# An LSTM over a context: one recurrence of 32 batches, or two of 16

## Chip, cores and metric

The kernel runs on one core of a Trainium2 chip. The metric is the device time of one execution in microseconds (us), the median of several runs. The engines of a core are TensorE (PE; its weight loads are shown apart, as PEld), VectorE (DVE), ScalarE (ACT), GpSimd (POOL) and SyncE (SP). Each works through a queue of its own in order, and they wait for each other on semaphores.

## The reference

Four levels of a small Perceiver, each with a cross attention, a self attention and a feed-forward part. The change concerns the cross attention of level 2, an LSTM with attention over 257 context rows in every one of its 32 steps:

```python
def attend(h):
    q = h @ Wq.T
    scores = jnp.einsum('bc,bsc->bs', q, context)
    alpha = jax.nn.softmax(scores, axis=-1)
    ctx = jnp.einsum('bs,bsc->bc', alpha, context)
    return jnp.tanh(jnp.concatenate([ctx, h], axis=-1) @ Wout.T + b_out)

def step(carry, x_t):
    h, c, attn = carry
    inp = jnp.concatenate([x_t, attn], axis=-1)
    gates = inp @ W_ih.T + b_ih + h @ W_hh.T + b_hh
    i, f, g, o = jnp.split(gates, 4, axis=-1)
    c = jax.nn.sigmoid(f) * c + jax.nn.sigmoid(i) * jnp.tanh(g)
    h = jax.nn.sigmoid(o) * jnp.tanh(c)
    out = attn_out = attend(h)
    return ((h, c, attn_out), out)
```

There are 32 batches, hidden size and context width are 128, all in fp32.

## The kernel before

`context_lstm` has three blocks. The first prepares what does not depend on the state: the context multiplied by Wq (`keysT`) and by the context part of Wout (`rows`, and `lastrow` for the 257th row), and the gates of x for all steps (`gx`). The second is the recurrence, 32 steps written out. The third turns the outputs and adds them to X.

In the recurrence the state lies with the 128 hidden units on the partitions and the batches in columns. A step, with t counting steps:

- Gates: `gates_of_x` (the identity times `gx`, L1851), `gates_of` with `w_h` and h, and with `w_a` and the last output (both in the helper `by_columns`, L1847). `by_columns` cuts the weights into four 32-column pieces that go to the four column tiles of the array. A matmul in fp32 is two pairs of weight load and matmul instruction. Two PSUM banks for the gates alternate.
- ACT takes the tanh of all gates (L1932; sigmoids are made of tanh by scaling). DVE makes the cell c (L1971 to L1974) and the output gate spread over batch columns (L1977), ACT the tanh of c (L1935), DVE `hbd` (L1984), in which each batch has its own group of 8 columns with h in one of them and zero in the others, and h itself (L1988).
- `score` (L1861): batch by batch, the 8 columns against that batch's keys, 257 columns wide, four batches at once in the four column tiles. The rows of 8 batches add up in one bank. The batches are split in two halves x = 0, 1 (by their place i in a group of 8), with a bank of scores each.
- Softmax: DVE takes the maximum (`top`, L1960), ACT the exponentials with their sum (L1938), PE turns them (`turn_probs`, two transposes, L1867), and DVE spreads the turned probabilities to own columns (L1955).
- `weigh` (L1873): the spread probabilities against `rows`, 128 columns wide, in two chunks of keys; both halves add to the same bank CTX. DVE adds the last context row (L2008, `cx`).
- Output: `w_o` times h and `cx` times `share` (one over the sum, L1967) in bank OUT, then a tanh on ACT (L1941) and a copy into `outs` (L1944). This output is needed by the next step's gates.

PE's queue in a step is: `w_a` gates; `gates_of_x` of the next step; one filler matmul of 512 columns (L1888), whose result is not used; scores of half 0; scores of half 1 but for its last; `turn_probs` of half 0; the last scores; 24 of the 32 weighing products of half 0 (each is a pair of instructions); `turn_probs` of half 1; the rest of the weighing; w_o and `w_h` products; the output product; more `w_h`. So the weighing of both halves ends before the context sum, the output, the gates and the cell of the step begin, and the scores of the next step begin behind these.

`head_start` is a block of its own that raises semaphores once.

Of the kernel before, what the change touches and what calls it, by code (L numbers as in the profile page):

```python
# [20 lines left out]
ALU = mybir.AluOpType  # L21
ACT = mybir.ActivationFunctionType
AX = mybir.AxisListType

P = 128
D = 128
# [1683 lines left out]
def context_lstm(env, X, zT, ctxT):  # L1710
# [13 lines left out]
    GATES, CTX, OUT = (0, 7), 5, 6  # L1724
    TURNED, SCORES = (1, 2), (3, 4)
    HALF = 4
    with ExitStack() as s:
        keysT = env.sb(s, "scored_ctxT", [P, BATCH, KEYS])
        rows = env.sb(s, "projected_ctx", [P, BATCH, 2, D])
        lastrow = env.sb(s, "projected_ctx_last", [P, D])  # L1730
        gx = env.sb(s, "gates_of_x", [P, SEQ + 1, 4, BATCH])
# [5 lines left out]
        attn = env.sb(s, "attn", [P, BATCH])  # L1737
        h2 = env.sb(s, "h2", [P, BATCH])
        c2 = env.sb(s, "c2", [P, BATCH])
        gt = env.sb(s, "gates_tanh", [P, 4, BATCH])  # L1740
        u = env.sb(s, "in_part", [P, BATCH])
        f = env.sb(s, "kept_part", [P, BATCH])
        tc = env.sb(s, "tanh_c", [P, BATCH])
        gate_spread = env.sb(s, "out_gate_spread", [P, 4, 8, 8])
        hbd = env.sb(s, "h_spread", [P, 4, 8, 8])
# [4 lines left out]
        pT = [env.sb(s, f"probsT_spread{x}", [P, 2, 4, HALF, 8]) for x in range(2)]  # L1750
        share = env.sb(s, "inv_of_row", [P, 4, 8])
        in_half = [env.sb(s, f"row_in_half{x}", [P, 1]) for x in range(2)]
        last_prob = [env.sb(s, f"last_prob{x}", [P, 1]) for x in range(2)]
        cx = env.sb(s, "ctx_sum", [P, D])
# [5 lines left out]

        head_start(env, [S["attn_ready"]])
        with nc.Block() as block:
            @block.vector
            def _(dve):
# [7 lines left out]
                nc.vector.tensor_scalar(gb[:, 0:3], gb[:, 0:3], 0.5, None, ALU.mult).then_inc(S["weights_ready"], 1)  # L1772
                for x in range(2):
                    of_half = batch_of_row.rearrange("p (j i) -> p j i", i=8)[:, :, HALF * x:HALF * (x + 1)]
                    nc.vector.tensor_reduce(in_half[x][:, :], of_half, AX.XY, ALU.add)
                nc.vector.memset(attn[:, :], 0.0)
                nc.vector.memset(h2[:, :], 0.0)
                nc.vector.memset(c2[:, :], 0.0)
                nc.vector.memset(gx[:, SEQ, :, :], 0.0)
# [3 lines left out]
                nc.vector.memset(PS[:, CTX, :], 0.0)  # L1783
# [7 lines left out]
                nc.vector.tensor_copy(lastrow[:, :], PS[:, CTX, 0:D])  # L1791

            @block.tensor
            def _(pe):
# [13 lines left out]
                for j in range(4):  # L1808
                    last = nc.tensor.matmul(PS[32 * j:32 * j + 8, CTX, 0:D], ctxT[:, 8 * j:8 * j + 8, KEYS - 1],
                                            w("oc"), start=True, stop=True)  # L1810
# [28 lines left out]

        with nc.Block() as block:  # L1840
            @block.tensor
            def _(pe):
# [7 lines left out]
                def gates_of_x(t, bank):  # L1850
                    nc.tensor.matmul(PS[:, bank, 0:4 * BATCH], ident,  # L1851
                                     gx[:, bass.ds(t, 1), :, :].rearrange("p o g b -> p (o g b)"),
                                     start=True, stop=False)

                def gates_of(weights, state, i, bank, last=False):
                    return by_columns(bank, slice(i * BATCH, (i + 1) * BATCH), weights[:, i * P:(i + 1) * P],
                                      state[:, :], False, last)

                def score(x, i):
                    for j in range(4):  # L1860
                        last = nc.tensor.matmul(PS[32 * j:32 * j + 8, SCORES[x], 0:KEYS], hbd[:, j, HALF * x + i, :],  # L1861
                                                keysT[:, 8 * j + HALF * x + i, :], start=i == 0, stop=i == HALF - 1)
                    return last

                def turn_probs(x):
                    for c in range(2):
                        last = nc.tensor.transpose(PS[:, TURNED[x], c * P:(c + 1) * P],  # L1867
                                                   probs[x][:, c * P:(c + 1) * P], ident)
                    return last

                def weigh(x, c, i):
                    for j in range(4):
                        last = nc.tensor.matmul(PS[32 * j:32 * j + 8, CTX, 0:D], pT[x][:, c, j, i, :],  # L1873
                                                rows[:, 8 * j + HALF * x + i, c, :],
                                                start=x + i + c == 0, stop=x * c * i == HALF - 1)
                    return last

                gates_of_x(0, GATES[0])
                for i in range(4):
                    gates_of(w_h, h2, i, GATES[0])  # L1880
                for t, (now, then) in enumerate((GATES, GATES[::-1]) * (SEQ // 2)):
                    pe.wait_ge(S["attn_ready"], FIRST + t)
                    for i in range(4):
                        last = gates_of(w_a, attn, i, now, last=i == 3)
# [17 lines left out]
                    for i in range(HALF):  # L1902
                        weigh(0, 0, i)
# [333 lines left out]
```

## Time and profile before

| | us |
|---|---|
| median of 3 runs | 1428.67 (1428.07 to 1428.69) |
| the profiled execution | 1432.49 |
| its span, first to last instruction | 1430.7 |
| PE busy in it | 1242.8 (87%) |
| DVE busy | 736.5 (51%) |
| ACT busy | 473.9 (33%) |
| the loop of 32 steps in it | about 632 to 1002 |

Busy is the time in which at least one instruction of an engine is in flight. Matmuls are pipelined and their ends are modelled and a matmul's duration is not the time that it adds. In a timeline a row gives the start, the time from the first start to the last end, the engine, the source line, the operation, what it writes and reads, shapes and count; in brackets the idle time of the engine before it and what ended that.

### The profile page before, as it was taken

The page shows a single profiled execution, that of the slowest core. Times are in us where ns is not written, and L with a number is a line of the kernel's source. Part 1 is how long each engine was busy: PE and PEld are TensorE (multiplying, and loading weights), DVE is VectorE, ACT ScalarE, POOL GpSimd, SP SyncE. Part 2 cuts the span into 40 slices and gives each one's busy share as a digit, 9 for nine tenths or more (in the row PEclk, how much of TensorE's full clock was granted, in tenths as well). Part 3 has the DMA queues.
Part 4 walks back from the last instruction along what each step waited for, and adds up shares of the span by engine and source line. Part 5 has one row for each costly group of instructions (what it writes and reads, how often), then busy time and mean ns, then how long its engine had stood idle before and what let it go on. Part 6 is the DMA issues. An engine that isn't in the chain of part 4 may idle for free. (4 is left out here: it accounts for less than half of the span.)

```text
span 1430.7 us, 42890 instructions
## 1 busy us (share of the span) xinstructions
PE 1242.8 (87%) x18299; PEld 875.4 (61%) x18299; DVE 736.5 (51%) x2213; ACT 473.9 (33%) x1242; POOL 130.4 (9%) x218
## 2 busy tenths in 40 slices
PE   6999777999878899799999999999868799977888
PEld 3777345777535799665555555555445477744566
DVE  3777556999765555523333333333556412156533
ACT  2444323666432233241111111111325043424233
POOL 2221001111110143200000000000000000000000
PEclk8999778999977899999999999999888799997899
DMA  6000000000000223000000000000110011000011
GB/s 278 1 2 1 1 2 1 2 2 2 2 1 2 61 87 88 1 1 3 3 4 3 3 3 3 4 3 3 51 55 19 30 31 42 17 0 2 2 37 37
DMA packets 7956, 31.90 MB, mean 22 GB/s; under 512 B 883, under 2 KB 2931, under 8 KB 7444
## 3 DMA queue, kind: packets, MB, share of 16 engines
q1 hardware_dynamic: 7786, 29.41, 6.0%
q8 instruction: 134, 2.20, 0.7%
q14 instruction: 36, 0.29, 0.1%
HBM read 28.88 MB, written 0.53 MB: 21 GB/s over the span
## 5 line engine op out<-in xcount | busy, mean ns | idle before, releaser
L1861 PE MATMUL banks<-scored_ctxT,h_spread 128*8 128x257 f32 x2048 | 124.4, 383 | 13.5 <-DVE h_spread L1984 13.5
L1873 PE MATMUL banks<-projected_ctx,probsT_spread 128*8 128x128 f32 x4096 | 124.3, 273 | 0.0
L1873 PEld LDWEIGHTS banks<-projected_ctx,probsT_spread 128*8 128x8 f32 x4096 | 102.0, 89 | 19.9 <-DVE probsT_spread L1955 10.7
L845 ACT ACTIVATE probs<-banks,minus_top 128x257 f32<-128x257 f32 x192 | 88.9, 474 | 75.9 <-DVE minus_top L874 75.9
L1519 DVE SCALAR_TENSOR_TENSOR acc<-banks,gate_col,acc 128x128 f32<-128x128 f32 x128 | 44.9, 351 | 129.1 <-PE banks L1480 123.7
L1495 ACT ACTIVATE hidden<-banks,expert 128x512 f32<-128x512 f32 x96 | 66.0, 687 | 123.6 <-PE banks L1468 123.2
L295 POOL TENSOR_TENSOR rstd<-var_eps,constants 128x4 f32<-128x4 f32 x32 | 32.7, 1021 | 784.7 <-DVE var_eps L283 784.7
L1861 PEld LDWEIGHTS banks<-scored_ctxT,h_spread 128*8 128x8 f32 x2048 | 50.0, 90 | 88.2 <-DVE h_spread L1984 40.7
L1480 PEld LDWEIGHTS banks<-expert,hidden 128*128 128x128 f32 x768 | 88.3, 192 | 7.7 <-issue 7.7
L1468 PE MATMUL banks<-zT,expert 128*128 128x512 f32 x192 | 89.0, 615 | 3.3 <-DVE acc L1510 3.3
L1480 PE MATMUL banks<-expert,hidden 128*128 128x128 f32 x768 | 88.3, 275 | 0.0
L238 PE MATMUL banks<-constants 128*128 128x512 f32 x52 | 46.8, 1052 | 46.4 <-PEq L272 13.3
L792 PE MATMUL banks<-constants,probs 128*86 128x128 f32 x576 | 77.2, 276 | 4.6 <-ACT probs L845 4.6
L1938 ACT ACTIVATE probs<-banks,minus_top 128x257 f32<-128x257 f32 x64 | 30.6, 478 | 147.5 <-DVE minus_top L1960 147.5
L874 DVE TENSOR_REDUCE minus_top<-banks 128x2 f32<-128x514 f32 x96 | 63.6, 690 | 21.7 <-PE banks L783 21.7
L792 PEld LDWEIGHTS banks<-constants,probs 128*86 128x86 f32 x576 | 63.8, 123 | 6.8 <-ACT probs L845 6.7
L879 DVE COPY probsT<-banks 86x384 f32<-86x384 f32 x128 | 65.1, 543 | 2.3 <-PE banks L792 2.2
L1955 DVE TENSOR_TENSOR probsT_spread<-banks,constants 128x128 f32<-128x128 f32 x128 | 31.3, 287 | 64.3 <-PE banks L1867 64.3
L1468 PEld LDWEIGHTS banks<-zT,expert 128*128 128x128 f32 x192 | 36.7, 198 | 44.5 <-issue 44.5
L244 PE MATMUL banks<-constants,same_place 128*128 128x512 bf16 x172 | 53.7, 473 | 11.4 <-PEq L272 6.7
L801 PE MATMUL banks<-probsT,v 86*32 86x128 f32 (+1 forms) x1152 | 56.8, 282 | 3.2 <-ACT probsT L851 1.3
L783 PE MATMUL banks<-kT,q_spread 32*128 32x257 f32 (+1 forms) x384 | 47.0, 437 | 14.0 <-DVE X L910 7.7
(321 smaller groups left out, 2244.1 us busy)
## 6 DMA issues: line engine op xcount, KB each, us to landing
expert<-L1f_experts_dram SPq DMA_DIRECT2D x16, 514.0 KB, 3.5
ctx_rows<-ctx_rows_dram SPq DMA_DIRECT2D x1, 4128.0 KB
ctxT<-ctxT_dram SPq DMA_DIRECT2D x1, 4112.0 KB, 14.5
expert<-L2f_experts_dram SPq DMA_DIRECT2D x8, 514.0 KB, 3.5
weights<-weights_dram SPq DMA_DIRECT2D x1, 3809.0 KB, 23.1
expert<-L3f_experts_dram SPq DMA_DIRECT2D x8, 257.0 KB, 2.7
constants<-constants_dram SPq DMA_DIRECT2D x1, 530.0 KB, 5.1
X<-x_dram SPq DMA_DIRECT2D x1, 512.0 KB, 4.2
```

What stands on the lines that cost most here:

```text
L244: env.nc.tensor.matmul(env.bank(bank), env.same_place[:, :], env.C[:, 0:BANK // 2].bitcast(BF16), start=True, stop=True)
L783: last = nc.tensor.matmul(PS[:, bank_of(k, c), 0:KEYS], qbd[k % 2][row(c), :, :], kT[k % 2][row(c), :], start=True, stop=True)
L792: last = nc.tensor.transpose(PS[0:KCH, bank_of(k, c), i * P:(i + 1) * P], probs[k % 2][:, c, i * KCH:(i + 1) * KCH], ident)
L801: last = nc.tensor.matmul(PS[row(c), bank_of(k, SUMS), 0:P], v[k % 2][:, i, row(c)], probsT[k % 2][:, c, i, :], start=i == 0, stop=i == 2)
L845: nc.scalar.activation(probs[k % 2][:, c, 0:KEYS], PS[:, bank_of(k, c), 0:KEYS], ACT.Exp, bias=ntop[k % 2][:, c:c + 1], accum_out=total[k ...
L874: nc.vector.tensor_reduce(ntop[k % 2][:, c:c + 2], PS[:, bank_of(k, c):bank_of(k, c) + 2, 0:KEYS], AX.X, ALU.max, negate=True).then_inc(S[ ...
L879: nc.vector.tensor_copy(probsT[k % 2][:, c, :, :], PS[0:KCH, bank_of(k, c), 0:3 * P].rearrange("p (i r) -> p i r", r=P)).then_inc(S["dve_p ...
L1468: nc.tensor.matmul(PS[:, u % 4, :], wt[x][:, f * P:(f + 1) * P], zT[:, half * BANK:(half + 1) * BANK], start=True, stop=True).then_inc(S[" ...
L1480: last = nc.tensor.matmul(PS[:, 4 + t % 4, 0:D], h[x][:, f, t * P:(t + 1) * P], wt[x][:, hidden + f * D:hidden + (f + 1) * D], start=f == ...
L1495: nc.scalar.activation(h[x][:, f, half * BANK:(half + 1) * BANK], PS[:, u % 4, :], func, bias=wt[x][:, hidden + n_f * D + f:hidden + n_f * ...
L1861: last = nc.tensor.matmul(PS[32 * j:32 * j + 8, SCORES[x], 0:KEYS], hbd[:, j, HALF * x + i, :], keysT[:, 8 * j + HALF * x + i, :], start=i ...
L1873: last = nc.tensor.matmul(PS[32 * j:32 * j + 8, CTX, 0:D], pT[x][:, c, j, i, :], rows[:, 8 * j + HALF * x + i, c, :], start=x + i + c == 0 ...
```

## The change

The 32 batches become two recurrences of 16, the halves x = 0, 1 that the scores were already split into. Each half has its own gates bank, scores bank, CTX bank and own tiles for h, c, gates, spread, probabilities, context sum and share; columns of 32 become 16, groups of 8 become 4. So the gates and output products are issued once per half, with 16 columns each. `turn_probs` becomes an ordinary product by `turner`, a 0/1 matrix that puts the probabilities into their own columns at once (64 columns), so that DVE's spreading is a plain copy. ACT writes the outputs straight into `outs`, and the gates read them there with a stride. In the first step no `w_a` product is issued. The filler shrinks to 256 columns and moves behind the output of half 1. `head_start` and its block are dropped. The order on PE, ACT and DVE is written anew; output and gates of half 0 stand among the weighing of half 1.

```diff
-    GATES, CTX, OUT = (0, 7), 5, 6
-    TURNED, SCORES = (1, 2), (3, 4)
+    GATES, CTX, SCORES, OUT, TURNED = (0, 7), (5, 1), (3, 4), 6, 2
+    HALF, OWN = 4, BATCH // 2
-        head_start(env, [S["attn_ready"]])
...
+                nc.vector.tensor_tensor(turner[:, :, :, :], row_of.unsqueeze(3).broadcast_to([P, 4, HALF, HALF]),
+                                        mine[:, :, :, :], ALU.mult)
...
+        def nth(t, x):
+            return 2 * t + x + 1
...
+                def gates_of(weights, state, x, stop):
+                    for i in range(4):
+                        last = by_columns(GATES[x], slice(i * OWN, (i + 1) * OWN), weights[:, i * P:(i + 1) * P], state,
+                                          False, stop and i == 3)
+                    return last
+                def of_hidden(t, x):
+                    pe.wait_ge(S["h_ready"], nth(t, x))
+                    by_columns(OUT, slice(x * OWN, (x + 1) * OWN), w_o[:, :], h2[x][:, :], True, False)
+                    if t + 1 < SEQ:
+                        gates_of_x(t + 1, x)
+                        gates_of(w_h, h2[x][:, :], x, False)
+                def out(t, x):
+                    pe.wait_ge(S["cx_ready"], nth(t, x))
+                    by_columns(OUT, slice(x * OWN, (x + 1) * OWN), cx[x][:, :],
+                               share[x][:, :, :].rearrange("p j i -> p (j i)"), False, True
+                               ).then_inc(S["out_done"], 1)
+                def gates_of_attn(t, x):
+                    pe.wait_ge(S["attn_ready"], nth(t - 1, x))
+                    if t < SEQ:
+                        gates_of(w_a, outs_by_half[:, :, x, :, t - 1], x, True).then_inc(S["gates_done"], 1)
+                def turn_probs(t, x):
+                    pe.wait_ge(S["exped"], nth(t, x))
+                    for c in range(2):
+                        last = nc.tensor.matmul(PS[:, TURNED, c * 4 * OWN:(c + 1) * 4 * OWN],
+                                                probs[x][:, c * P:(c + 1) * P],
+                                                turner[:, :, :, :].rearrange("p j i m -> p (j i m)"), start=True, stop=True)
+                    last.then_inc(S["turned"], 1)
...
+                for t in range(SEQ):
+                    pe.wait_ge(S["h_spread"], nth(t, 0))
+                    for i in range(HALF):
+                        last = score(0, i)
+                    last.then_inc(S["scored"], 1)
+                    pe.wait_ge(S["h_spread"], nth(t, 1))
+                    for i in range(HALF - 1):
+                        score(1, i)
+                    turn_probs(t, 0)
+                    score(1, HALF - 1).then_inc(S["scored"], 1)
+                    of_hidden(t, 0)
+                    pe.wait_ge(S["pT_ready"], nth(t, 0))
+                    for n in range(5):
+                        weigh(0, n)
+                    turn_probs(t, 1)
+                    for n in range(5, 2 * HALF):
+                        last = weigh(0, n)
+                    last.then_inc(S["summed"], 1)
+                    pe.wait_ge(S["pT_ready"], nth(t, 1))
+                    for n in range(4):
+                        weigh(1, n)
+                    out(t, 0)
+                    for n in range(4, 7):
+                        weigh(1, n)
+                    gates_of_attn(t + 1, 0)
+                    weigh(1, 7).then_inc(S["summed"], 1)
+                    of_hidden(t, 1)
+                    out(t, 1)
+                    nc.tensor.matmul(PS[:, TURNED, 0:2 * P], ident, zT[:, 0:2 * P], start=True, stop=True)
+                    gates_of_attn(t + 1, 1)
```

ACT's order:

```diff
+                for t in range(SEQ):
+                    exp(t, 0)
+                    exp(t, 1)
+                    out(t, 0)
+                    gates(t + 1, 0)
+                    cell(t + 1, 0)
+                    out(t, 1)
+                    gates(t + 1, 1)
+                    cell(t + 1, 1)
```

and DVE's:

```diff
+                for t in range(SEQ):
+                    cell(t, 1)
+                    hidden(t, 1)
+                    top(t, 0)
+                    turned(t, 0)
+                    top(t, 1)
+                    shares(0)
+                    turned(t, 1)
+                    shares(1)
+                    ctx_sum(t, 0)
+                    cell(t + 1, 0)
+                    ctx_sum(t, 1)
+                    hidden(t + 1, 0)
```

On DVE `cell` is the wait for the gates' tanh and the four operations up to `gate_spread`; `hidden` is the wait for the tanh of c, `hbd` and h; `turned` is the copy of the turned probabilities, `ctx_sum` the context sum. `weigh(x, n)` issues four products, `score(x, i)` as well.

## Rows read from the trace of the kernel before

**Rows 1.** Stretch of the loop: length, busy us of PE, PEld, DVE, ACT, POOL; clock; DMA.
```profile
632.00:996.00 364.00, 332.99 (x8813) 209.83 (x8798) 138.51 (x630) 69.82 (x253) 0.00 (x0) 1.00 0.01 3
```

**Rows 2.** Timeline of one step up to its last weighing.
```profile
704.27 3.24 PE L1861 MATMUL banks<-scored_ctxT,h_spread 128*8 128x257 f32 x56 [0.43 <-DVE h_spread L1984]
...
707.44 0.44 PE L1867 MATMUL banks<-constants,probs 128*128 128x128 f32 x2
...
707.81 0.62 PE L1861 MATMUL banks<-scored_ctxT,h_spread 128*8 128x257 f32 x8
707.92 0.49 DVE L1955 TENSOR_TENSOR probsT_spread<-banks,constants 128x128 f32<-128x128 f32 x2 [1.23 <-PE banks L1867]
...
708.27 1.50 PE L1873 MATMUL banks<-projected_ctx,probsT_spread 128*8 128x128 f32 x48
708.50 0.43 DVE L1960 TENSOR_REDUCE minus_top<-banks 128x1 f32<-128x257 f32 x1
...
709.69 0.44 PE L1867 MATMUL banks<-constants,probs 128*128 128x128 f32 x2
...
710.06 2.39 PE L1873 MATMUL banks<-projected_ctx,probsT_spread 128*8 128x128 f32 x80
```

**Rows 3.** Timeline, the rest of that step and the next scores.
```profile
712.16 0.24 PEld L1847 LDWEIGHTS banks<-h,w_out_hidden 128*32 128x32 f32 x8
712.27 0.24 PE L1847 MATMUL banks<-h,w_out_hidden 128*32 128x32 f32 x8
...
712.52 0.35 DVE L2008 SCALAR_TENSOR_TENSOR ctx_sum<-projected_ctx_last,last_prob,banks 128x128 f32<-128x128 f32 x1 [1.35 <-PE banks L1873]
...
712.92 0.27 PE L1847 MATMUL banks<-inv_of_row,ctx_sum 128*32 128x32 f32 x8 [0.35 <-DVE ctx_sum L2008]
...
713.00 0.37 PE L1847 MATMUL banks<-h,w_hidden 128*32 128x32 f32 x24
713.26 0.29 ACT L1941 ACTIVATE attn<-banks,weights 128x32 f32<-128x32 f32 x1 [3.73 <-PE banks L1847]
...
713.60 0.46 PE L1847 MATMUL banks<-attn,w_attn 128*32 128x32 f32 x32 [0.22 <-ACT attn L1941]
...
713.98 0.30 PEld L1851 LDWEIGHTS banks<-gates_of_x,constants 128*128 128x128 f32 x2
...
714.13 0.28 ACT L1932 ACTIVATE gates_tanh<-banks 128x128 f32<-128x128 f32 x1 [0.27 <-PE banks L1847]
...
714.31 1.02 PE L1888 MATMUL banks<-zT,constants 128*128 128x512 f32 x2
714.44 0.19 DVE L1971 SCALAR_TENSOR_TENSOR in_part<-gates_tanh 128x32 f32<-128x32 f32 x1 [1.57 <-ACT gates_tanh L1932]
...
714.92 0.42 DVE L1977 SCALAR_TENSOR_TENSOR out_gate_spread<-gates_tanh,constants 128x256 f32<-128x256 f32 x1
715.04 0.23 ACT L1935 ACTIVATE tanh_c<-c 128x32 f32<-128x32 f32 x1 [0.63 <-DVE c L1974]
715.41 0.49 DVE L1984 TENSOR_TENSOR h_spread<-out_gate_spread,tanh_c 128x128 f32<-128x128 f32 x2
...
715.76 3.23 PE L1861 MATMUL banks<-scored_ctxT,h_spread 128*8 128x257 f32 x56 [0.42 <-DVE h_spread L1984]
```

**Rows 4.** Waits in the recurrence (us in total, times, longest us).
```profile
ACT attn L1941 <- PE banks L1847: 119.3, 32, 3.7
```

**Rows 5.** Timeline elsewhere: streams of 128-wide loads; a COPY by form.
```profile
456.92 1.86 PEld L1322 LDWEIGHTS banks<-weights,zT 128*128 128x128 f32 x16 [1.28 <-issue]
...
1269.29 1.75 PEld L1018 LDWEIGHTS banks<-weights,qT 128*128 128x128 f32 x15 [0.24 <-issue]
...
L1666 DVE COPY slots_out<-banks 128x128 f32<-128x128 f32 x16 | 4.7, 292 | 29.4 <-PE banks L1600 29.4
```

**Rows 6.** Timeline at the start of the first block.
```profile
592.46 0.59 ACT L319 COPY zT<-banks 128x512 f32<-128x512 f32 x1 [0.50 <-PE banks L306]
593.65 0.73 PEld L1799 LDWEIGHTS banks<-ctxT,weights 128*128 128x128 f32 x4 [1.42 <-issue]
```

More of the change, by code:

```diff
@@ L1807, in _ @@
                     last.then_inc(S["rows_done"], 1)
-                for j in range(4):
-                    last = nc.tensor.matmul(PS[32 * j:32 * j + 8, CTX, 0:D], ctxT[:, 8 * j:8 * j + 8, KEYS - 1],
-                                            w("oc"), start=True, stop=True)
+                for x in range(2):
+                    for j in range(4):
+                        b = 8 * j + HALF * x
+                        last = nc.tensor.matmul(PS[32 * j:32 * j + HALF, CTX[0], x * D:(x + 1) * D],
+                                                ctxT[:, b:b + HALF, KEYS - 1], w("oc"), start=True, stop=True)
                 last.then_inc(S["rows_done"], 1)
@@ L1878, in _ @@
[L1878 to L1884, printed above, removed]
-                    last.then_inc(S["gates_done"], 1)
-                    gates_of_x(t + 1, then)
-                    nc.tensor.matmul(PS[:, TURNED[0], :], ident, zT[:, 0:BANK],
-                                     start=True, stop=True)
-                    pe.wait_ge(S["h_spread"], t * 2 + 1)
+                        last = nc.tensor.matmul(PS[:, TURNED, c * 4 * OWN:(c + 1) * 4 * OWN],
+                                                probs[x][:, c * P:(c + 1) * P],
+                                                turner[:, :, :, :].rearrange("p j i m -> p (j i m)"), start=True, stop=True)
@@ new lines, in turn_probs, with weigh @@
+                    last.then_inc(S["turned"], 1)
+                def weigh(x, n):
+                    c, i = n // HALF, n % HALF
+                    for j in range(4):
+                        last = nc.tensor.matmul(PS[32 * j:32 * j + HALF, CTX[x], 0:D], pT[x][:, c, j, i, :],
+                                                rows[:, 8 * j + HALF * x + i, c, :], start=n == 0, stop=n == 2 * HALF - 1)
+                    return last
+                for x in range(2):
+                    gates_of_x(0, x)
+                    gates_of(w_h, h2[x][:, :], x, True).then_inc(S["gates_done"], 1)
@@ new lines, in shares, with ctx_sum @@
+                    nc.vector.tensor_scalar(share[x][:, :, :], row_of, inv[x][:, :], None, ALU.mult)
+                def ctx_sum(t, x):
+                    dve.wait_ge(S["summed"], nth(t, x))
+                    nc.vector.scalar_tensor_tensor(cx[x][:, :], lastrow[x][:, :], probs[x][:, KEYS - 1:KEYS],
+                                                   PS[:, CTX[x], 0:D], ALU.mult, ALU.add).then_inc(S["cx_ready"], 1)
+                nc.vector.memset(PS[:, CTX[1], :], 0.0)
+                cell(0, 0)
```

215 lines of the change are left out of this document (80 added, 135 removed).

## The prediction

> **What bounds the kernel now.** I looked for the stage first. The clock view says that TensorE runs at 1.00 of its 2.4 GHz level all through the recurrence and that 632 to 996 us hold 333 us of PE time [rows 1]. That looks like a PE-bound stage, but busy counts the tails of pipelined matmuls and the filler of L1888 with its 1.02 us a step [rows 3], so it hides a serial part.
>
> The timeline of one step tells it better. Time zero is the first score matmul (704.27). Up to the last weighing PE never waits for long: scores to 707.44, transposes to 707.81, last scores to 708.26, weighing, transposes at 709.69, weighing to 712.16 [rows 2]: 7.9 us, some 7 of them the two bulk products. Then comes a chain in which one engine works at a time: context sum 712.52, its product 712.92, tanh 713.26, gates 713.60, their tanh 714.13, cell 714.44, tanh of the cell 715.04, spread 715.41, scores 715.76 [rows 3]. One period is 715.76 - 704.27 = 11.49 us. The waits agree: ACT sits 119.3 us in 32 waits for the output product, most of each while PE weighs, and the longest is 3.7 us, as their mean (119.3/32), so the steps are alike [rows 4].
>
> The change puts the tail of half 0 under the weighing of half 1. So the question is what the doubled small PE work costs, and which waits are left.
>
> **Prices.** A burst of narrow products (32 columns, 32-wide weights): 8 of them span 0.24 us and 24 span 0.37, so 16 more cost 0.13 us, 8 ns each [rows 3]. After the change as many are issued per half, with 16 columns. Bounds: no dearer than now, and no cheaper than what the columns give back. A score of 257 columns costs 55 ns (56 in 3.08 us, 707.44 less the switch below), a weighing of 128 costs 27.3 (below) [rows 2], 0.21 ns a column, so 16 columns fewer are 3.4 ns and a narrow product 4.6. I take 8 ns: where 128-wide loads feed matmuls of few columns, 16 loads take 1.86 us for 16 columns and 15 take 1.75 us for one column, 0.111 us each [rows 5], so the load sets the pace, and these loads stay 32 wide. So 32 narrow products cost 0.25 us, 8 cost 0.06. The Trainium skill (TensorEngine Tiling, Instruction Overhead) says that a matmul of one column takes as long as one of 60, and warns against tiling a dimension that is already small; the one-column stream agrees, and by that rule halving the columns gives nothing back (11.83 us a step below), by columns alone it would be 11.47.
>
> A change between 32-wide tiles and the full array: the 48 weighings from 708.27 are through at 709.58, at 27.3 ns each, and the transposes' load is at 709.69 [rows 2]. I take 0.09 us for the switch, as the first products of a run start a little slower.
>
> The probabilities' turn: now two transposes, 0.37 us until the next scores load [rows 2]. The change makes it two ordinary fp32 products by `turner`, four load and matmul pairs of 64 columns. Bounds: the same 0.37, or two more loads at 0.11, 0.58. I take 0.58, by the pace of 128-wide loads. The Trainium skill (Perfetto Trace Analysis, Transposes) says to use a transpose and not a standard matmul for this; at the transposes' price kept, the step would be 11.41 us.
>
> `gates_of_x` moves from the idle tail between two blocks of narrow products: two switches in the stream, 0.09 in, and its two loads as the transposes' two, 0.37, out included. With 8 products of w_o and 32 of w_h one `of_hidden` is 0.06 + 0.09 + 0.37 + 0.25 = 0.77 us.
>
> **PE's queue after the change**, from the first score of a step:
>
> - scores and the switch, as now: 3.17. Turn 0: 3.75. Last scores, 0.45 as now: 4.20. `of_hidden` 0: 4.97.
> - weighing of half 0: a stretch of 80 runs from 710.06 to the next load at 712.16 and its stream to 712.27 [rows 2, 3], 27.3 ns each. 40 of them: 6.06. Switch and turn 1: 6.73. 24 more: 7.39.
> - weighing of half 1: 32, 8.26; `out` 0, 8.32; 24, 8.98. Here half 0's gates (w_a) are due.
>
> What PE would wait for on the way is there, in places barely. Turn 0 reaches DVE 0.48 + 0.21 after its start; a COPY of 128 columns takes 0.29 [rows 5]: ready at 4.2 for 4.97. The second top starts 0.69 after its scores, as now (707.81 to 708.50 [rows 2]), at 4.44, and its exponentials are there at most 1.19 later (708.50 to 709.69 [rows 2]), 5.6 for 6.15. Turn 1's copy is ready at 7.2 for 7.39. Context sum 0 starts 0.25 after the last weighing of half 0 and PE has it 0.40 later (712.27, 712.52, 712.92 [rows 3]): 8.04 for 8.26. The output of half 0 takes 0.34 to ACT and 0.34 back [rows 3]: 8.94 for 8.98.
>
> - w_a of half 0 to 9.23, the last 8 weighings to 9.45, `of_hidden` 1 to 10.22. Now `out` 1 waits for context sum 1.
> - That sum is DVE work, and DVE's order has `cell(t+1, 0)` before it. It could start at 9.7, but cell 0 is queued ahead and waits for the tanh of the gates issued at 8.98. As now, gates to tanh are 0.53, tanh to DVE 0.31, DVE's first to `gate_spread` 0.48 [rows 3]; I take 0.06 off for half the columns and add 0.11 for the spread of 64 elements (two of 128 span 0.49 [rows 3], so one holds DVE for some 0.2, and half as many elements for half of it). So context sum 1 starts at 10.35 and PE has it 0.40 later, at 10.75: PE stands 0.53 us.
> - `out` 1 with its start to 10.86, the filler of 256 columns at half of 1.02 [rows 3] with two switches, 11.55. The output of half 1 is back at 10.75 + 0.68 = 11.43, so the filler ends the wait, by 0.12. w_a of half 1 takes 0.28 as after a wait now (713.60 to 713.98 [rows 3], less the switch): 11.83. The next scores of half 0 follow at once, since `hidden(t+1, 0)` comes right behind context sum 1 and is ready by 11.1.
> - The scores of half 1 need its spread when those of half 0 are through, 32/56 of 3.08 = 1.76 into the next step. With the distances of the tail [rows 3], each a few hundredths shorter for half the columns: gates 11.55, tanh 12.06, cell 12.33, tanh of the cell 12.91, spread 13.24, PE 13.53, which is 1.70. In time by 0.06.
>
> The period becomes 11.83 us against 11.49: 0.34 us longer, times 32 is 10.9 us. The tail of half 0 is indeed hidden, but 11.3 of the 11.83 us are PE work, where now it is 7.9 up to the last weighing and under 1 us of products that something waits for behind it.
>
> **Outside the steps.** The block of `head_start` goes: the gap there is 592.46 + 0.59 to 593.65, 0.60 us [rows 6], for it and for the change of block that stays. Between nothing and 0.6, I take the half, -0.3. The first step has no w_a, -0.3; the last has its second half behind the first, +0.3. Four more products and a second copy of the last context rows lie beside the gates of x, nothing. Sum: 10.9 - 0.3 = +10.6 us. The profiled execution took 1432.49 us (span 1430.7) and so goes to 1443.1; the median of the runs, 3.8 us lower, goes from 1428.67 to **1439**. Its own range is 1433 to 1446 (0.2 us a step either way, mainly columns and DVE spacing).
>
> **Rivals.** *Narrow products go by their columns.* 4.6 ns each takes 0.11 off each of three bursts of 32 on the path and 0.03 off w_o and `out`: 11.47, no change, 1428. For it: the stream is no shorter than the load now, so the row does not part the two. Against it: the few-column rows. Chance 0.14.
>
> *Loads hide everywhere* (the other side): PE pulls loads ahead, so that the turns also go by columns, below the transposes' price. That takes 0.42 more for the turns and some for gates_of_x: 11.0, 32 x 0.49 less, 1413. It decides faster from a period under 11.40. Against it: 0.111 us a load for one column [rows 5], in a stream with nothing else to do. Chance 0.10.
>
> *Half 1 comes late.* The slack of 0.04 us before w_a of half 0 and of 0.06 before the scores of half 1 is less than my working is good for; both waits sit in PE's queue, and everything behind them moves too. 0.3 us late is 12.13 us a step, 1449. For it: two chains now share DVE and ACT, and each has its drains. Chance 0.16.
>
> **How the numbers follow.** The forecast has 0.60. The range goes from the first rival's 1428 to 1449 and leaves out the second and some of the third. Faster or slower by 0.2% is about 2.9 us, 0.09 us a step, and that is about what a measurement here can tell. Slower: the forecast nearly whole and the third rival, 0.75. Same: 0.15. Faster: 0.10.
>
> **What would show it.** Period of the context sums: 11.8. PE's wait for context sum 1 of some 0.5 us a step, with `cell` of half 0 right ahead of it on DVE; no wait at w_a of half 0. Turn: 0.58 us for four products instead of 0.37 for two. Bursts of 32 at 0.25 us. I am wrong if PE reaches w_a of half 0 much before 9.0, if narrow products run at half price, or if the clock falls below 1.00, which nothing here suggests: PE's stand of 0.53 us is near the 0.42 that now ends every step at 715.76 [rows 3].

## The result and the profile after

The changed kernel takes 1450.6 us (median of four runs, 1445.97 to 1452.22) against 1428.68 for the kernel before (1428.07 to 1429.1): a ratio of 1.0149, interval 1.0124 to 1.0173. It is slower, as forecast, but by 21.9 us where 10.6 were forecast, and 1.6 us beyond the top of the range, 1449. The profiled execution took 1449.45 us with a span of 1447.7.

First the stretch of the loop, beside [rows 1]:

```profile
632.00:996.00 364.00, 355.14 (x10972) 263.45 (x10972) 133.09 (x664) 78.90 (x302) 0.00 (x0) 1.00 0.02 4
```

The clock is 1.00 as before, so no part of the loss in the loop is the clock's. (In every run the lower level stands there only around the start of the first step, for 3 to 7 us.) PE's busy time goes from 333 to 355 us of 364: with its tails and its filler counted, PE work all but fills the loop, as the working of the prediction had it.

Then one step of the timeline. Its first score, of line L1886, starts at 731.93. The names of the tiles tell which of [rows 2, 3] a row answers to; only `turner` stands in place of the transposes' `constants`, and `outs` in place of `attn`.

```profile
735.13 0.66 PE L1893 MATMUL banks<-turner,probs 128*128 128x64 f32 x4
...
735.72 0.62 PE L1886 MATMUL banks<-scored_ctxT,h_spread 128*4 128x257 f32 x8
...
736.15 0.23 PE L1851 MATMUL banks<-h,w_out_hidden 128*32 128x16 f32 x8
...
736.31 0.43 PE L1862 MATMUL banks<-gates_of_x,constants 128*128 128x64 f32 x2
...
736.68 0.45 PE L1851 MATMUL banks<-h,w_hidden 128*32 128x16 f32 x32
...
736.95 1.28 PE L1901 MATMUL banks<-projected_ctx,probsT_spread 128*4 128x128 f32 x40
...
738.16 0.66 PE L1893 MATMUL banks<-turner,probs 128*128 128x64 f32 x4
...
738.75 1.71 PE L1901 MATMUL banks<-projected_ctx,probsT_spread 128*4 128x128 f32 x56
...
740.28 0.23 PE L1851 MATMUL banks<-inv_of_row,ctx_sum 128*32 128x16 f32 x8
...
740.60 0.29 ACT L1961 ACTIVATE outs<-banks,weights 128x16 f32<-128x16 f32 x1 [3.17 <-PE banks L1851]
...
740.99 0.54 PE L1851 MATMUL banks<-outs,w_attn 128*32 128x16 f32 x32
...
741.34 0.41 PE L1901 MATMUL banks<-projected_ctx,probsT_spread 128*4 128x128 f32 x8
...
741.60 0.22 ACT L1946 ACTIVATE gates_tanh<-banks 128x64 f32<-128x64 f32 x1 [0.72 <-PE banks L1851]
...
741.86 0.18 DVE L1984 SCALAR_TENSOR_TENSOR in_part<-gates_tanh 128x16 f32<-128x16 f32 x1 [1.85 <-ACT gates_tanh L1946]
...
742.10 0.45 PE L1851 MATMUL banks<-h,w_hidden 128*32 128x16 f32 x32
...
742.29 0.22 DVE L1989 SCALAR_TENSOR_TENSOR out_gate_spread<-gates_tanh,own_column 128x64 f32<-128x64 f32 x1
...
742.42 0.34 DVE L2021 SCALAR_TENSOR_TENSOR ctx_sum<-projected_ctx_last,probs,banks 128x128 f32<-128x128 f32 x1
...
742.82 0.25 PE L1851 MATMUL banks<-inv_of_row,ctx_sum 128*32 128x16 f32 x8 [0.28 <-DVE ctx_sum L2021]
...
743.00 0.17 DVE L2001 SCALAR_TENSOR_TENSOR h<-gates_tanh,tanh_c 128x16 f32<-128x16 f32 x1
743.00 0.30 PEld L1938 LDWEIGHTS banks<-zT,constants 128*128 128x128 f32 x2
743.00 0.70 PE L1938 MATMUL banks<-zT,constants 128*128 128x256 f32 x2
743.14 0.29 ACT L1961 ACTIVATE outs<-banks,weights 128x16 f32<-128x16 f32 x1 [0.52 <-PE banks L1851]
743.63 0.43 PEld L1851 LDWEIGHTS banks<-outs,w_attn 128*32 128x32 f32 x32 [0.33 <-ACT outs L1961]
743.63 0.56 PE L1851 MATMUL banks<-outs,w_attn 128*32 128x16 f32 x32
...
743.99 0.82 PE L1886 MATMUL banks<-scored_ctxT,h_spread 128*4 128x257 f32 x9
```

The next step's scores start at 743.99, so this period is 12.06 us, where 11.83 was forecast. Measured from 731.93, with the forecast in brackets: turn of half 0 at 3.20 [3.17], weighing of half 0 at 5.02 [4.97], turn of half 1 at 6.23 [6.15], output product of half 0 at 8.35 [8.26], w_a of half 0 at 9.06 [8.98], the last weighing at 9.41 [9.23], context sum of half 1 at 10.49 [10.35], its product at 10.89 [10.75], w_a of half 1 at 11.70 [11.55]. The forecast runs along within 0.09 us for nine microseconds; then 0.10 is lost in the burst of w_a of half 0 (0.35 us from 740.99 to 741.34, where 0.25 was forecast), and 0.08 in that of half 1 (0.36 us from 743.63 to 743.99, where 0.28 was forecast).

Over the whole loop the period of the context sums of half 0 has a median of 12.04 and a mean of 12.08 us (before: 11.49 and 11.51). The stage of the recurrence, from the layer norm ahead of it to the one behind it, takes 437.9 us:

```profile
586.42 0.87 DVE L277 BATCH_NORM_STATS2 stats<-X 128x6 f32<-128x128 f32 x4 [0.38 <-PEq L1702]
...
1024.37 0.87 DVE L277 BATCH_NORM_STATS2 stats<-X 128x6 f32<-128x128 f32 x4 [1.58 <-PEq L206]
```

In the kernel before these two stand 419.1 us apart:

```profile
586.73 0.87 DVE L277 BATCH_NORM_STATS2 stats<-X 128x6 f32<-128x128 f32 x4 [0.37 <-PEq L1702]
...
1005.83 0.87 DVE L277 BATCH_NORM_STATS2 stats<-X 128x6 f32<-128x128 f32 x4 [1.57 <-PEq L206]
```

So 18.8 us are lost in this stage, of which 32 x 0.572 = 18.3 in the steps. I use the stage's length below beside the medians of whole runs, because the stages that the change does not touch moved as well: the one behind the recurrence took 61.2 us in the first profile and 58.5 in this one, and 52.2 to 59.6 in those of the experiments. Its granted clock moved with it: 0.81 at 61.2 us, 0.84 at 59.6, 0.88 at 58.5, 0.97 at 52.2. All stages but that of the recurrence took 1011.6 us of the span in the first profile, 1009.8 in this one, and 1003.0 to 1020.7 in the others. So a whole run can differ by more than one of the edits below is worth, with no difference in the recurrence.

### The profile page after: what moved, and what is told of

It is laid out like the page before. It is cut to its first block and busy times, and to the rows that moved or that the text cites. A ratio compares the mean times of both kernels' runs of the same rounds, so it can differ in the third digit from the quotient of the medians.

```text
span 1447.7 us, 48330 instructions
## 1 busy us (share of the span) xinstructions
PE 1281.3 (89%) x20959; PEld 940.4 (65%) x20959; DVE 737.6 (51%) x2279; ACT 486.0 (34%) x1306; POOL 130.5 (9%) x218
## 5 line engine op out<-in xcount | busy, mean ns | idle before, releaser
L1901 PE MATMUL banks<-projected_ctx,probsT_spread 128*4 128x128 f32 x4096 | 132.0, 273 | 0.0
L1886 PE MATMUL banks<-scored_ctxT,h_spread 128*4 128x257 f32 x2048 | 126.2, 384 | 0.7 <-DVE h_spread L1998 0.7
L1901 PEld LDWEIGHTS banks<-projected_ctx,probsT_spread 128*4 128x4 f32 x4096 | 100.6, 87 | 3.6
L1886 PEld LDWEIGHTS banks<-scored_ctxT,h_spread 128*4 128x4 f32 x2048 | 54.1, 88 | 43.7 <-DVE h_spread L1998 4.7
L2011 DVE COPY probsT_spread<-banks 128x128 f32<-128x128 f32 x64 | 18.7, 292 | 98.5 <-PE banks L1893 98.5
L1984 DVE SCALAR_TENSOR_TENSOR in_part<-gates_tanh 128x16 f32<-128x16 f32 x64 | 11.2, 175 | 100.0 <-ACT gates_tanh L1946 100.0
```

Of the source, the lines that this page charges most:

```text
L1886: last = nc.tensor.matmul(PS[32 * j:32 * j + HALF, SCORES[x], 0:KEYS], hbd[x][:, j, i, :], keysT[:, 8 * j + HALF * x + i, :], start=i == 0 ...
L1901: last = nc.tensor.matmul(PS[32 * j:32 * j + HALF, CTX[x], 0:D], pT[x][:, c, j, i, :], rows[:, 8 * j + HALF * x + i, c, :], start=n == 0, ...
```

## The experiments

Theory after the first look: (A) w_a's products read the outputs with a stride of 128 bytes, which the products of w_h don't do, and that is the missing 0.2 us a step. Rival (B): narrow products are slower than priced among the weighing, or DVE and ACT come late. Beside it the terms of the forecast are tested one by one. A ratio compares a run with the kernel before in the same set of runs (medians 1430.27, 1428.6 and 1428.75 us). The groups of products of the changed kernel over the whole loop (count, busy us, mean ns of one):

```profile
L1893 PE MATMUL banks<-turner,probs 128*128 128x64 f32 x256 | 42.1, 287 | 0.0
L1851 PE MATMUL banks<-outs,w_attn 128*32 128x16 f32 x1984 | 34.4, 218 | 0.2 <-issue 0.2
...
L1851 PE MATMUL banks<-h,w_hidden 128*32 128x16 f32 x2048 | 29.4, 185 | 0.9 <-issue 0.7
```

w_a and w_h have the same shapes and the same helper, and differ by 33 ns in the mean.

**The kernel before again.** No edit.

> The kernel before, unchanged, for a second profile. Between the two profiles the loop grew by 19.9 us (first score to last context sum 365.7 and 385.6), yet the spans grew by 17.0 and the medians of the runs by 21.9. Theory: what differs lies outside the loop and changes from run to run, so this profile shows the same 11.49 us a step and a time near 1428.7, with the 3.8 us that the first profiled run had above its median in other stages. Rival: profiling itself adds 3.8 us; then this profiled run is near 1432.5 again.

Measured: 1429.48 us, step 11.48, stage 419.0. The loop repeats itself to 0.01 us a step, and the profile's time is near the median this time, so the 3.8 us that the first profile had above the median lay in other stages. This is one run.

**Outputs stored step by step.** `outs` becomes [hidden, step, half, batch], so that ACT writes and w_a reads 16 neighbours; the last block turns the outputs batch by batch in place of it, with 32 narrow products instead of 8 transposes.

```diff
-        outs = env.sb(s, "outs", [P, BATCH, SEQ])
+        outs = env.sb(s, "outs", [P, SEQ, 2, OWN])
...
-                        gates_of(w_a, outs_by_half[:, :, x, :, t - 1], x, True)
+                        gates_of(w_a, outs[:, t - 1, x, :], x, True)
```

> The changed kernel with the outputs kept by step and half, so that the 16 columns that the w_a gates read lie side by side (in the change they lie 128 bytes apart); the last block turns them batch by batch, some 1 us more, once. Theory: the read with a stride makes a w_a burst of 32 last 0.35 us where the w_h bursts take 0.25, on the path twice a step; with columns side by side both take 0.25, a step 11.84 us instead of 12.04, 32 x 0.2 less 1 = 5.4 us faster than the changed kernel, near 1445. Rival: the w_a bursts are slow because each starts behind a wait with an empty queue; then they stay at 0.35 and the time is 1 us longer.

The same groups in this run, and the burst of half 1 in one step:

```profile
L1850 PE MATMUL banks<-h,w_hidden 128*32 128x16 f32 x2048 | 29.0, 185 | 0.4 <-issue 0.4
L1850 PE MATMUL banks<-outs,w_attn 128*32 128x16 f32 x1984 | 28.4, 185 | 0.0
```

```profile
743.81 0.45 PE L1850 MATMUL banks<-outs,w_attn 128*32 128x16 f32 x32
...
744.08 1.25 PE L1885 MATMUL banks<-scored_ctxT,h_spread 128*4 128x257 f32 x17
```

w_a is now w_h's equal, 185 ns, and the burst lasts 0.27 us to the next scores instead of 0.36. (B) and the expectation's rival fall with that. The step falls from 12.04 to 11.85, near the forecast's 11.83; the stage from 437.9 to 431.9. The whole run does not show it (1450.75 us; ratio 1.0124 to before, 1.0087 to 1.0161): the stages outside the recurrence took 1020.7 us in its profile, 10.9 more than in that of the changed kernel. (A) is shown for the step; that it makes the whole run faster is not.

**The context sum of half 1 ahead of the cell of half 0 on DVE.**

```diff
                     ctx_sum(t, 0)
+                    ctx_sum(t, 1)
                     cell(t + 1, 0)
-                    ctx_sum(t, 1)
```

> The changed kernel with DVE's order turned at one place: context sum of half 1 ahead of the cell of half 0. Theory: PE's wait before the output of half 1 (0.48 us in the trace, context sum 1 starts 0.6 us after its last weighing is through) is DVE's order, nothing else; with the sum first, PE goes from the w_h burst straight to the output, 0.46 us a step less, 11.58, 14.7 us faster than the changed kernel, near 1436. Rival: the cell of half 0, now 0.2 us later, is what the next scores then wait for, and the step stays above 11.9.

The context sum of half 1 and the `out` of half 1 that waits for it, in one step:

```profile
740.90 0.35 DVE L2021 SCALAR_TENSOR_TENSOR ctx_sum<-projected_ctx_last,probs,banks 128x128 f32<-128x128 f32 x1 [1.81 <-PE banks L1901]
741.17 0.17 DVE L1984 SCALAR_TENSOR_TENSOR in_part<-gates_tanh 128x16 f32<-128x16 f32 x1
...
741.18 0.44 PE L1851 MATMUL banks<-h,w_hidden 128*32 128x16 f32 x32
...
741.46 0.26 PE L1851 MATMUL banks<-inv_of_row,ctx_sum 128*32 128x16 f32 x8
```

From the start of the burst of w_h to `out` it is 0.28 us here and 0.72 in the changed kernel (742.10 to 742.82): PE no longer stands. I call a step undisturbed that has the length to which the steps keep returning; it is 11.59 here and 12.02 in the changed kernel, so the order on DVE costs 0.43 us a step, where the forecast had a stand of 0.53. Measured: 1436.6 us (ratio 1.0059, 1.0026 to 1.0092), stage 426.8. But the mean step is 11.74, only 0.34 less than before the edit: some steps are 0.2 to 1.0 us longer than the rest.

**No filler.** The product of L1938 is left out (its result is not used).

> The changed kernel without the filler matmul of 256 columns (its result is used nowhere). Theory: the filler outlasts the output's way back by 0.15 us, so a step loses 0.15 and the whole 4.8 us against the changed kernel, near 1446, with the clock at 1.00. Rival: the filler holds the clock; without it the granted clock of the loop falls below 1.00 and the steps get longer than 12.04.

`out` and w_a of half 1 in one step:

```profile
741.96 0.26 PE L1851 MATMUL banks<-inv_of_row,ctx_sum 128*32 128x16 f32 x8 [0.27 <-DVE ctx_sum L2020]
...
742.62 0.57 PE L1851 MATMUL banks<-outs,w_attn 128*32 128x16 f32 x32 [0.41 <-ACT outs L1960]
```

The step is 11.89 us, 0.15 less, and w_a starts 0.66 us after `out` where it was 0.81 (742.82 to 743.63). The clock is still 1.00 in the loop, so the rival falls. In the timeline above the row of w_a at 743.63 is put down to ACT's output; ACT was in time, and the filler still ran. Taking it out, and not the name of the releaser, told which came last: 0.15 us of filler. The whole takes 1437.23 us (ratio 1.0065, 1.0042 to 1.0088), 13.4 under the changed kernel; only 6.1 of it is in the stage. The outputs stored step by step have the same stage, 431.9 against 431.8, and a whole of 1450.75: the rest is the other stages.

**Transposes again for the turn.** DVE spreads what they give by two products with `mine`.

```diff
-                                                probs[x][:, c * P:(c + 1) * P],
-                                                turner[:, :, :, :].rearrange("p j i m -> p (j i m)"), start=True, stop=True)
+                        last = nc.tensor.transpose(PS[:, TURNED, c * P:(c + 1) * P], probs[x][:, c * P:(c + 1) * P], ident)
```

> The changed kernel with the probabilities turned as before the change: two transposes a half in place of two products by the 0/1 matrix, and DVE spreading them (two operations of 64 output elements... each) in place of one copy. Theory: a turn takes 0.37 us of PE instead of 0.59, both turns lie on the path up to half 0's gates, and DVE's longer spreading is covered, so the step is 0.44 us shorter, 11.60 against 12.04. Rival: DVE's second operation makes the context sum of half 0 late and PE waits for it at the output of half 0; then less than 0.25 us is won.

A turn and the weighing behind it, and two context sums of half 1:

```profile
817.13 0.44 PE L1893 MATMUL banks<-constants,probs 128*128 128x128 f32 x2
...
817.50 1.71 PE L1899 MATMUL banks<-projected_ctx,probsT_spread 128*4 128x128 f32 x56
...
821.17 0.34 DVE L2022 SCALAR_TENSOR_TENSOR ctx_sum<-projected_ctx_last,probs,banks 128x128 f32<-128x128 f32 x1
...
832.76 0.34 DVE L2022 SCALAR_TENSOR_TENSOR ctx_sum<-projected_ctx_last,probs,banks 128x128 f32<-128x128 f32 x1
```

The two transposes take 0.37 us to the next products (817.13 to 817.50) where the four products by `turner` take 0.59 (738.16 to 738.75). The period is 832.76 - 821.17 = 11.59 us, median 11.60, as expected; the whole 1432.58 us in a single run. The rival falls.

**Sum first, and the gates of x behind the turning.** The DVE order of above, and `gates_of_x` right behind `turn_probs`, where PE would wait otherwise.

> The changed kernel with DVE's order turned as in the run with the context sum of half 1 first, and with the gates of x issued right behind each turn of the probabilities, where the array is whole anyway, instead of between the narrow products of w_o and w_h. Theory: each of the two places saves two changes between whole array and tiles (0.09 us each) and a little of the pair, 0.23 us, both on the path now that PE no longer waits at the output of half 1: a step of 11.6 less 0.3 to 0.45, 11.15 to 11.3, the rest going to a wait for the context sum of half 1. Rival: a change of tiling costs nothing by itself, only the pair of loads does; then the step stays at 11.6.

Measured: 1444.11 us in a single run, undisturbed step 11.48. The expectation of 11.15 to 11.3 failed: moving the gates of x gained 0.11 us on the run with the sum first alone, and not 0.3 to 0.45. The mean is 11.80, with more long steps, and the stage, 429.0, is longer than with the sum first alone, 426.8.

**All four edits** (outputs by step, no filler, sum first, gates of x behind the turning).

> The changed kernel with four edits together: context sum of half 1 ahead of the cell of half 0, gates of x behind the turns, outputs kept by step and half, no filler. Theory: counted from the runs of the single edits, PE reaches the next scores after 11.03 us and the spread of half 0 is ready at 11.05, so the step is 11.05, against 11.49 of the kernel before: 14 us faster than the kernel before, near 1416. Rival: without the filler and with PE waiting for the output of half 1, something else (the clock, or the scores of half 1 waiting for their spread) holds the step at 11.4 or more, and the time is not below that of the kernel before.

Measured: 1435.72 us (ratio 1.0075, 1.0042 to 1.0107), undisturbed step 11.29, mean 11.47, stage 420.7. The expectation of 11.05 failed. The gains of the sum order, the filler and the gates of x overlap: what PE saves ahead of w_a it now spends waiting for ACT's output (16.1 us in 29 waits between 640 and 970 us). And the long steps eat 0.18 us a step.

**What the long steps are.** In the trace's records of single instructions (a few are missing, so I count in steps that have all their pairs), nearly every one is a single halt within the stream of narrow products, in w_h, w_a or `out`, or in the first scores, with nothing that PE waits for. I numbered the pairs of weight load and matmul from the first score of the loop (366 a step in the changed kernel, 364 without the filler, 280 before). Halts stand at numbers that leave 96 when divided by 128, in every variant alike: the pairs 312 of step 12 and 308 of step 26 in the changed kernel, 330 of step 13 and 328 of step 20 in the run with the sum first. An exception is one halt in the third step that several of them share, as `out` or w_a of half 1 begins. The clock is not the cause: after the first step no run has a stretch of the loop below 1.00. The packets of the instruction queue, from 640 to 980 us (packets, MB, share), of the kernel before, then of the changed one:

```profile
q8 instruction: 65, 1.06, 1.4%
```

```profile
q8 instruction: 80, 1.31, 1.6%
```

340 us are 29.6 steps of 280 pairs and 28.1 of 366: 128 and 129 pairs a packet, and a packet has 16 KB.

Theory (C): instructions come in blocks of 128 pairs, the next block is fetched only about when one is entered, and a block of mostly narrow products is used up before the next is there. Rival (D): something beside the program hits PE at random.

**Transposes and all four edits.**

> The version of the run before with one more part undone: the turning products are transposes again, with VectorE spreading what they give (so the outputs lie step by step, the filler is gone, both context sums stand ahead of the next cell in VectorE's order, the gates of x follow the turning). If the terms measured one by one add up, the undisturbed step is 11.29 - 0.43 = 10.86 us. The irregular stalls in the narrow bursts, 0.18 us a step in the run before, come on top: in the records they all stand at pairs of TensorE instructions whose number, counted from the first score of the loop, leaves 96 when divided by 128, and they end about 1.4 us after a 16 KB packet of the instruction queue has landed. Theory (instructions come in blocks of 128 pairs, and a block that is used up in under 3 us leaves TensorE standing): mean step 11.05 to 11.15, stage of the recurrence 420.7 - 32 x 0.38 = about 408 us, whole 1415 to 1424, under the 1428.7 of before. Rival (VectorE's longer spreading ends the step's waits once PE is faster): undisturbed step 11.1 or more, whole 1424 to 1432.

Measured: 1415.85 us (1412.56 to 1421.5), ratio 0.9899, 0.986 to 0.9938: faster than the kernel before. Undisturbed step 10.75, mean 10.96, stage 403.0 us. The rival did not come; the theory's 11.05 to 11.15 was 0.1 too high. In the steps with complete records all intervals that are late by over 0.15 us, ten within the steps and two at their ends, stand at numbers that leave 96; one of them, in w_h:

```profile
915.83 0.37 PE L1850 MATMUL banks<-h,w_hidden 128*32 128x16 f32 x21
...
916.99 0.22 PE L1850 MATMUL banks<-h,w_hidden 128*32 128x16 f32 x5 [0.79 <-issue]
```

The bracket gives 0.79 us of idle time, ended by "issue", which means by nothing that the profile shows.

**384 pairs a step, with the ends of blocks moved.** Twelve narrow products without a reader fill each step up to three blocks, so that the ends of blocks fall on the same pairs in every step; 36 or 18 such products ahead of the loop set on which.

```diff
+                pad(36)                   # 18 in the second run
                 for x in range(2):
                     gates_of_x(0, x)
...
                     out(t, 1)
+                    pad(12)
                     gates_of_attn(t + 1, 1)
```

> The run above with twelve narrow products of 16 columns that nobody reads, in TensorE's wait for the second half's attended output: a step then has 384 pairs of TensorE instructions, three times 128, so that every step meets the ends of blocks at the same three places; and 36 such products ahead of the loop, which put these places at the pairs 24, 152 and 280 of a step: in the first scores, in the weighing, and at its end, where the records of the other runs show no stall. The twelve take 12 x 16 ns = 0.19 us, inside a wait of some 0.5 us. Theory of the blocks: no irregular steps, mean step = undisturbed step, 10.85 to 10.95 us, stage 402 to 405 us. Rival (the stalls come from something that runs beside the program, and fall on TensorE's bursts by chance): as many irregular steps as in the run above, mean step 0.15 to 0.3 above the undisturbed one.

> The same loop as the run above, to the instruction; only 18 products stand ahead of it instead of 36, so that the ends of blocks fall on the pairs 60, 188 and 316 of every step, the last of them inside the second half's burst of w_h, where the records of the other runs show stalls of 0.4 to 0.9 us. Theory of the blocks: nearly every step stalls there, mean step 0.4 to 0.8 us above that of the run above (11.3 to 11.7), stage 415 to 428 us. Rival (stalls by chance): the same step as in the run above, within 0.05 us.

Scores at the pair 24 in the run with 36, then w_h at the pair 316 in the run with 18, in two steps:

```profile
735.55 1.49 PE L1884 MATMUL banks<-scored_ctxT,h_spread 128*4 128x257 f32 x24
...
737.62 1.71 PE L1884 MATMUL banks<-scored_ctxT,h_spread 128*4 128x257 f32 x28 [0.57 <-issue]
```

```profile
763.54 0.45 PE L1850 MATMUL banks<-h,w_hidden 128*32 128x16 f32 x26
...
764.49 0.21 PE L1850 MATMUL banks<-h,w_hidden 128*32 128x16 f32 x2 [0.50 <-issue]
...
774.50 0.45 PE L1850 MATMUL banks<-h,w_hidden 128*32 128x16 f32 x26
...
775.72 0.21 PE L1850 MATMUL banks<-h,w_hidden 128*32 128x16 f32 x2 [0.77 <-issue]
```

With 36 ahead, 28 of the 31 complete steps halt at the pair 24, for 0.15 to 0.79 us beyond the 0.19 that this interval has in the other run, and at the pair 316 no step is late by a nanosecond more than 1. With 18 ahead, all 31 complete steps halt at the pair 316, for 0.64 to 0.96 us, and 30 of 31 pass the pair 24 undisturbed. Two loops of the same instructions halt where an end of a block was put: the blocks of 128 pairs are shown, and (D) falls. That PE stands there for its next instructions is inferred, from three counts over the steps with complete records. There is one 16 KB packet for 128 pairs. In 777 of 778 block ends of eleven runs the last packet to land had begun between 1.2 us before and 1.8 us after PE entered the block that ends there, so about one block ahead. And in all 106 halts of over 0.14 us at block ends PE went on 1.2 to 1.6 us after such a packet had ended; the packets took 0.88 to 1.54 us.

Of the blocks that PE went through in under 3.0 us, 97 of 194 ended in a halt; of the slower ones, 1 of 584. So a block used up that fast is nearly always needed and not enough: the pair 280 in the run with 36 ends one of 2.66 us, without a halt. What else decides stays open.

The sizes that I expected failed. The pair 24 was no harmless place: from the pair 280 to it 2.9 us pass, 3.1 with the last interval. So this run had no gain (mean step 11.05, stage 406.5; 1413.84 us, ratio 0.9885, 0.9845 to 0.9924). And the other was no slower (11.01, stage 405.4; 1416.66 us in a single run), the same within 0.05 us, as the rival had it; by the length of the step the two theories are not told apart, only by the places. Its halt replaces waits: in the run with 36 the interval before `out` of half 1 is 0.28 us longer in the median, and that before w_a of half 1 0.21 us.

| run | undisturbed step | mean step | stage | whole |
|---|---|---|---|---|
| before | 11.49 | 11.51 | 419.1 | 1428.68 |
| changed | 12.02 | 12.08 | 437.9 | 1450.6 |
| outputs by step | 11.85 | 11.87 | 431.9 | 1450.75 |
| no filler | 11.89 | 11.88 | 431.8 | 1437.23 |
| sum first | 11.59 | 11.74 | 426.8 | 1436.6 |
| transposes (1 run) | 11.59 | 11.65 | 423.6 | 1432.58 |
| sum first, gates of x moved (1 run) | 11.48 | 11.80 | 429.0 | 1444.11 |
| all four edits | 11.29 | 11.47 | 420.7 | 1435.72 |
| and transposes | 10.75 | 10.96 | 403.0 | 1415.85 |

The mean is over the 31 intervals of the context sums of half 0, the last of which is shorter.

## Why the prediction was wrong in size

**The step that failed** is in the prices: "After the change as many are issued per half, with 16 columns. Bounds: no dearer than now". That bound was taken for w_a too, whose operand the diff makes a strided one: 16 outputs that lie 32 steps, 128 bytes, apart. A burst of 32 then takes 0.35 us and not 0.25, 11 ns a product and not 8. That of half 1 stands on PE's path; that of half 0 makes DVE's cell late, and behind the cell the context sum of half 1, for which PE waits. Together they cost 0.19 us a step, as undoing the stride alone shows, some 6 of the 11.3 us that the forecast missed and enough to leave the range. Without the stride the step is 11.85 where the forecast said 11.83, and the places agree as well: `out` of half 1 starts at 10.76 [10.75] in the median, w_a of half 1 at 11.58 [11.55]. I had described the stride and did not price it. The Trainium skill (Advanced Engine Details and Errata, SBUF Cachelines) says that accesses which go to a different 16-byte line each time pay a penalty; the trace agrees, with 11 ns against 8. The rest of the account was right: PE's queue sets the step, the tail of half 0 is hidden, and the doubled small products make the step longer.

**Terms that held.** Narrow products keep their 8 ns with half the columns: w_h's 32 take 0.27 us to the next products (736.68 to 736.95), where 4.6 ns each would be 0.15, so the rival by columns falls. The Trainium skill (TensorEngine Tiling (Array Packing), Instruction Overhead) says that a matmul of one column takes as long as one of 60; for 16 against 32 columns the trace agrees. The turn: 0.59 for 0.58, and undoing it gave back 0.44 a step, so the rival by which loads hide everywhere falls as well. `of_hidden` 0.80 for 0.77. The filler ends the wait: 0.15 for 0.12. PE stands for the context sum with the cell ahead of it on DVE: as said, with 0.43 to be had in place of 0.53. The rival of the late half 1 did not come: PE waits 0.7 us in the whole loop for a spread, in spite of a slack of 0.06. Its 12.13 us and 1449 lie near what was measured, by another mechanism.

**The rest.** The forecast of -0.3 us outside the steps came out at some +0.5 (18.8 less 18.3), and the long steps add 0.04 us a step, 1.3 us (mean 12.08, median 12.04). The forecast had no term for them. The remaining 3 us between the stage's 18.8 and the median's 21.9 are in no trace: in the two profiles the other stages took 1.8 us less after the change than before. These stages are the same in both kernels and move with their granted clock, as the stage behind the recurrence shows; what sets that clock from run to run stays open.

**Where the gain of the idea went.** The tail of half 0 is hidden as meant. It was paid for with four things, each of which could be undone: alone, the stride gave back 0.19 us a step, the turn by products 0.44, the order on DVE 0.43, the filler 0.15. With all four undone and the gates of x moved, two recurrences are 1.0% faster than one (0.986 to 0.9938).

## What to carry to other kernels

Price a product by how its operand lies, too: when a diff changes what is read in place, the burst that reads it needs a new price, and the same burst on an untouched operand beside it gives the comparison. When a stage fills one engine, look in the other engines' orders for what stands ahead of the work that it waits for; one exchanged line was worth 0.43 us an undisturbed step here, and 0.34 in the mean. And count instructions: where halving the columns doubles the products, the supply of instructions can begin to cost time, which shows as halts put down to "issue" that repeat at a fixed count. Compare the stage that was changed, and not only the whole run, when stages around it move by more than the edit is worth.

## What the hardware showed that I had not expected

Halts of PE of 0.14 to 1.2 us stand at the ends of blocks of 128 pairs of load and matmul, nearly all where such a block was used up in under 3.0 us: PE went on 1.2 to 1.6 us after a 16 KB packet of the instruction queue had ended. The kernel before, with 280 pairs in 11.5 us, has none at its 68 block ends, of which only two come after less than 3.0 us. The mean step lies 0.06 us above the undisturbed one in the changed kernel, 0.32 with the sum first and the gates of x moved, and 0.21 in the version with transposes and all four edits. The queue moved 65 packets in 340 us in the kernel before, 80 in the changed one and 87 in the version with transposes and all four edits:

```profile
q8 instruction: 87, 1.43, 1.7%
```

The Trainium skill (Runtime: NRT & Kernel Launch, Instruction fetch mechanics) says that instructions come in blocks of 16 KB, 256 instructions, and that the cost of crossing to the next is mostly hidden. The first agrees with the count of 128 pairs a packet of 16 KB; the second holds for the kernel before, which has no halt at a block's end, and not for the versions after it.
